# Expert stage: experts of eight tiles packed in one word, and the loop over tiles unrolled

## The edit

VectorE multiplies the row of experts by place values (1, 8, 64, ... again for each group of eight tiles), sums each group of eight, and writes nine integer words in place of 72 experts. TensorE and ScalarE load the nine words into registers at the start of the stage and get each expert with a shift and a mask. The loop over tiles is gone for all five engines: 72 tiles (and the five closing steps) are straight code. SyncE reads a tile's row before it waits for the tile's buffer, and waits for one table write instead of two. Eight memsets of place values are added at the kernel's start.

```diff
+                        for k in range(RING):
+                            dve.memset(place_values[:].rearrange("a (b k) -> a b k", k=RING)[:, :, k], float(1 << BITS * k))
...
                         dve.tensor_copy(tile_row[:], rows_of).then_inc(tiles_ready, 1)
-                        dve.tensor_copy(tile_expert[:], experts_of).then_inc(tiles_ready, 1)
-                        dve.wait_ge(table, 15)
+                        dve.tensor_tensor(placed_experts[:], experts_of, place_values[:], ALU.mult).then_inc(table, 1)
+                        dve.wait_ge(table, 16)
+                        dve.tensor_reduce(experts_by_word[:], placed_experts[:].rearrange("a (b k) -> a b k", k=RING),
+                                          AX_X, ALU.add).then_inc(table, 1)
+                        dve.wait_ge(table, 17)
+                        dve.tensor_copy(expert_words[:], experts_by_word[:]).then_inc(tiles_ready, 1)
...
             def tiles(eng, step):
 
-                for i in range(RING):
-                    step(i, i)
-                with eng.Fori(1, TILES // RING) as block_of:
-                    for k in range(RING):
-                        step(block_of * RING + k, k)
-                for i in range(TILES, TILES + DEPTH):
+                for i in range(TILES + DEPTH):
                     step(i, i % RING)
+
+            def read_words(eng):
+
+                return [eng.value_load(expert_words[0:1, b:b + 1], min_val=0, max_val=(1 << BITS * RING) - 1)
+                        for b in range(TILES // RING)]
+
+            def expert_in(words, j):
+
+                return (words[j // RING] >> (BITS * (j % RING))) & (E - 1)
...
                     def load(j, k):
+                        row = sp.value_load(tile_row[0:1, j:j + 1], min_val=0, max_val=TAIL)
                         if past(j, RING):
                             sp.wait_ge(y_ready, T * (j - RING) + T)
                             sp.nop(nofuse=True)
                             sp.wait_ge(ids_kept, j - RING + 1)
-                        row = sp.value_load(tile_row[0:1, j:j + 1] if isinstance(j, int) else
-                                            tile_row[0:1, bass.ds(j, 1)], min_val=0, max_val=TAIL)
...
-                    sp.wait_ge(tiles_ready, 2)
-                    for j in range(RING):
-                        load(j, j)
-                    with sp.Fori(1, TILES // RING) as block_of:
-                        for k in range(RING):
-                            load(block_of * RING + k, k)
+                    sp.wait_ge(tiles_ready, 1)
+                    for j in range(TILES):
+                        load(j, j % RING)
...
                     def output(j, k):
-                        e = pe.value_load(tile_expert[0:1, j:j + 1] if isinstance(j, int) else
-                                          tile_expert[0:1, bass.ds(j, 1)], min_val=0, max_val=E - 1)
+                        e = expert_in(words, j)
...
                     pe.wait_ge(tiles_ready, 2)
+                    words = read_words(pe)
...
                     def pick_w1(j, k):
-                        e = act.value_load(tile_expert[0:1, j:j + 1] if isinstance(j, int) else
-                                           tile_expert[0:1, bass.ds(j, 1)], min_val=0, max_val=E - 1)
+                        e = expert_in(words, j)
...
                     act.wait_ge(tiles_ready, 2)
+                    words = read_words(act)
```

More of the change, by code:

```diff
@@ L43, in build @@
     assert S == P and D == C * P and C == 3 and L == 2 and 2 * R == P and B % RING == 0 and CAP % P == 0
-    assert TILES % RING == 0 and TILES >= 2 * RING and E <= P
+    BITS = E.bit_length() - 1
+    assert TILES % RING == 0 and TILES >= 2 * RING and E <= P and E == 1 << BITS and BITS * RING <= 24
     ctx = ExitStack()
@@ L66, in build @@
         tile_row = sb("tile_row", [1, TILES], I32)
-        tile_expert = sb("tile_expert", [1, TILES], I32)
+        expert_words = sb("expert_words", [1, TILES // RING], I32)
         again = sb("again", [P, TILES, T], I32)
@@ L159, in build @@
             w2_spare_bottom = ring_sb(2, "w2_spare_bottom", [P, D], F32R)
+            place_values = sb("place_values", [1, TILES], F32, gnn_ctx)
+            placed_experts = sb("placed_experts", [1, TILES], F32, gnn_ctx)
+            experts_by_word = sb("experts_by_word", [1, TILES // RING], F32, gnn_ctx)
             per_tile = {}
```

## What the kernel has to compute

```
x = x + gnn(layernorm(x), adj)                      # two layers, all 128 samples
n = layernorm(x)                                    # 16384 tokens x 384
routes = argmax(softmax((n @ enc_w + enc_b) @ sw_w + sw_b))
h = gelu(n @ w1[routes] + b1[routes])               # 384 -> 64, own expert only
out = x + (h @ w2[routes] + b2[routes]) * route_prob_max
```

## The kernel as it stood

| what | value |
|---|---|
| median of 3 runs | 2115.87 us (2115.33 to 2116.46) |
| profiled execution, its own time | 2115.09 us |
| span of its trace | 2113.3 us |
| busy, whole span | PE 97%, DVE 82%, ACT 72%, POOL 67% |
| expert stage, first token load to last store | 1897.44 to 2110.02 us |
| in it, two stores per tile (L1600) | 144 of mean 1000 ns |
| in it, `row_ids` (L1590) | 72 of mean 231 ns |
| in it, matmuls L1450 / L1438 / L1463 / L1464 | 106.8 / 61.3 / 61.7 / 48.4 us busy |

### Its profile

One profiled execution on the slowest core, in us unless ns is written; L12 is line 12 of the kernel. 1 busy time (PEld: TensorE's weight loads), 2 busy tenths in 40 slices (PEclk: granted clock), 3 DMA queues, 4 the chain that ended last, 5 costly groups with the idle time before them and its releaser, 6 DMA issues. The chain is left out here.

```text
span 2113.3 us, 50215 instructions
## 1 busy us (share of the span) xinstructions
PE 2044.4 (97%) x12045; PEld 1900.5 (90%) x12046; DVE 1742.5 (82%) x5454; ACT 1521.7 (72%) x3901; POOL 1407.8 (67%) x3348
## 2 busy tenths in 40 slices
PE   5999999999999999999999999999999999949997
PEld 4999999999999999999999999999999999938996
DVE  5788888888888888888888888888888888758997
ACT  4777777777777777777777777777777777727785
POOL 2556666666666666666666666666666666646887
PEclk9999999999999999999999999999999999969999
DMA  7011111311111111111111111111111111027995
GB/s 198 23 36 45 45 48 44 108 57 47 43 51 51 44 50 51 51 43 47 48 46 44 51 48 42 51 51 46 48 51 51 43 48 47 30 68 243 276 296 186
DMA packets 94339, 153.20 MB, mean 72 GB/s; under 512 B 17622, under 2 KB 70876, under 8 KB 94083
## 3 DMA queue, kind: packets, MB, share of 16 engines
q1 hardware_dynamic: 75972, 99.61, 16.4%
q0 software_dynamic: 17408, 50.62, 6.2%
q10 hardware_dynamic: 704, 0.10, 0.0%
HBM read 96.11 MB, written 57.32 MB: 73 GB/s over the span
## 5 line engine op out<-in xcount | busy, mean ns | idle before, releaser
L419 PE MATMUL bank<-wT_hi,own_hi 128*128 128x384 f32 x1536 | 514.0, 335 | 1.6 <-ACT bank L628 1.6
L421 PE MATMUL bank<-wT_hi,own_lo 128*128 128x384 f32 x1536 | 514.5, 335 | 0.0
L420 PE MATMUL bank<-wT_lo,own_hi 128*128 128x384 f32 x1536 | 513.6, 334 | 0.0
L433 PE MATMUL bank<-own_hi 128*128 128x512 f32 x768 | 323.4, 421 | 5.6 <-ACT bank L642 5.5
L649 ACT ACTIVATE bank<-bank,sum_own 128x384 f32<-128x384 f32 x256 | 141.6, 553 | 233.1 <-issue 190.8
L435 PE MATMUL bank<-own_hi,own_lo 128*128 128x512 f32 x768 | 301.0, 392 | 0.0
L434 PE MATMUL bank<-own_lo,own_hi 128*128 128x512 f32 x768 | 300.0, 391 | 0.0
L419 PEld LDWEIGHTS bank<-wT_hi,own_hi 128*128 128x128 f32 x1536 | 288.9, 188 | 2.0 <-ACT bank L628 1.9
L420 PEld LDWEIGHTS bank<-wT_lo,own_hi 128*128 128x128 f32 x1536 | 288.8, 188 | 0.0
L421 PEld LDWEIGHTS bank<-wT_hi,own_lo 128*128 128x128 f32 x1536 | 288.8, 188 | 0.0
L1181 POOL TENSOR_TENSOR own_lo<-hT,own_hi 128x384 fp32r<-128x384 f32 x256 | 260.7, 1018 | 19.2 <-ACT own_hi L695 18.8
(11 more groups left out here) (210 smaller groups left out, 5780.7 us busy)
## 6 DMA issues: line engine op xcount, KB each, us to landing
tok<-buckets SPq DMA_DIRECT2D x72, 388.0 KB, 4.9
x_in<-in_x_dram SPq DMA_DIRECT2D x128, 192.0 KB, 2.6
x_res<-in_x_dram SPq DMA_DIRECT2D x128, 192.0 KB, 2.4
adj_in<-in_adj_dram SPq DMA_DIRECT2D x128, 64.0 KB, 2.6
buckets<-pads SPq DMA_DIRECT2D x9, 388.0 KB, 4.2
out_dram<-out_rows,row_ids POOLq DMA_INDIRECT x144
buckets<-rows,dest_words POOLq DMA_INDIRECT x128, 2.8
w_top<-in_L_ffn_w_dram SPq DMA_DIRECT2D x2, 768.0 KB
```

Source lines behind the costliest of these rows:

```text
L419: pe.matmul(o, hi, w_hi(l, m, c), start=False, stop=False, skip_group_check=True)
L420: pe.matmul(o, hi, w_lo(l, m, c), start=False, stop=False, skip_group_check=True)
L421: last = pe.matmul(o, lo, w_hi(l, m, c), start=False, stop=(c == C - 1), skip_group_check=True)
L433: pe.matmul(own_bank[:], hi, own_w_hi, start=False, stop=False, skip_group_check=True)
```

## On the chip

The edit hardly moved the run time (+0.18%).

Over 25 runs each, the changed kernel took 2119.19 us (2116.7 to 2123.56) and the kernel before 2115.84 us (2113.0 to 2120.09). The ratio is 1.0018, with a 95% interval of 1.0011 to 1.0024: slower by about 3.4 us. The profiled execution took 2117.34 us, with a span of 2115.6 us; before, 2115.09 and 2113.3 us.

The account below looks back on a forecast made before the run. The prediction took GpSimd to bound the last 213 us, at about 2.67 us a tile. Its terms, 0.8 + 0.6 - 0.2, made a gain of 1.2 us and a time of 2114.7 us, range 2112.2 to 2117.2.

Parts of the forecast that it names:

- the change acts on the last 213 us: Scope of the whole forecast: only the kernel's last 213 us were taken to be affected by the change.
- GpSimd sets the end, TensorE doesn't: Last 213 us: GpSimd, about 2.67 us a tile, is the tighter engine; TensorE's savings only lengthen its queue.
- TensorE's slow turn of 2.87 us: TensorE at eight loop turns: 2.87 us against 2.65 for a plain tile, some 2 us that straight code could return.
- GpSimd gains 0.8 us from its loop: GpSimd in the last 213 us: the loop's 0.1 us, eight times, is saved, a gain of 0.8 us.
- The 1.2 us stall on GpSimd, counted at one half: One GpSimd stall of 1.50 us where 0.30 is usual may not come back; half counted, 0.6 us gain.
- Table and words, 0.2 us at most: Before the stage's barrier: two more VectorE operations, mostly hidden, cost 0.2 us; nine word loads fit in a 3 us wait.
- The memsets at nothing: Kernel's start: the added memsets should hide behind the weight loads, so no cost was counted.
- The named way to a slower kernel, late fetches of straight code: GpSimd stalls 1.2 us for each of nine groups, adding 10.8 us, ending at 2125.9; slower by over 0.2%: 0.06.

## Looking back

### Why the prediction was wrong

The prediction said 2114.7 us, 1.2 us faster, and no change that counts. The kernel took 2119.2 us against 2115.8, ratio 1.0018 (1.0011 to 1.0024): slower, and outside the range of 2112.2 to 2117.2.

**The main cause is a loss outside the changed stage, and GpSimd held by VectorE inside it.** Three terms show in the traces. The largest is an address. The packed experts take 36 bytes in place of 288, and with the padding every tensor of the graph network moved down by 224 bytes. Between two fixed matmuls of that stage, 1364 us apart, some of TensorE's steps are 6 ns longer (72 of 192 of one kind, 2 ns on the mean), which makes 2.00 us. With the old addresses put back under the changed kernel the stretch took 1363.92 us, with tensors moved in the kernel before 1365.91 us, exactly as the kernel before (1363.91) and the changed one (1365.91). With the part of the stage ahead of that stretch it is 2.2 us.

The second term came with the eight memsets at the kernel's start. In the two kernels that have them, and in no other, the graph network took some 1.4 us more between 77 and 390 us, 0.9 us of it at 213 us, where VectorE stood idle for 0.44 us and its next operation then took 0.82 us beside one of GpSimd's, in place of 0.20. That the memsets bring it is argued: they are the only edit of the code that runs up to there, but none was run without the rest.

The third is that GpSimd's operations are held by VectorE: 3.3 us in the changed kernel's expert stage where it was 0.9 us, which made the stage 1.1 us longer in the traces (194.78 against 193.66 us from first to last store). With the loop unrolled alone the kernel took 3.5 us more than before (ratio 1.0017), with 6.3 us of such holding. With VectorE's normalise left out, unrolled and looped took 192.68 and 192.70 us from first to last store: the penalty is the holding, not the straight code.

The three, 2.2, 1.4 and 1.1 us, come to 4.7 us; the times gave 3.4, with 2.3 to 5.1 in the interval. So the terms are shown one by one in the traces, but their shares of the 3.4 us are not. The times do not rank them either: with the old addresses put back the ratio was still 1.0014 (1.0005 to 1.0023), and with the tensors moved alone it was 1.0008 (0.9999 to 1.0017).

**The step that failed: the change acts on the last 213 us.** It was read off the edited instructions. The edited allocations and the eight memsets were in the diff as well, and act on the other 1900 us: 2.2 and some 1.4 us, where the prediction had nothing.

**GpSimd sets the end, TensorE doesn't: right.** TensorE's slow turn of 2.87 us is gone (2.66 us a tile throughout), and the end did not come earlier; GpSimd stored for 8 us after the last combine, as before.

**GpSimd gains 0.8 us from its loop: the term with the wrong sign.** Eight tiles took 21.45 us, and 0.1 us of it was put down to the loop's turn, over 2.67 us a tile. The prediction's own lengths (two stores of 1.0, gaps of 0.30 and 0.16, `row_ids` of 0.23) add up to 2.69 us a tile and 21.52 for eight, so they left no turn to save; 2.67 comes out with the unheld `row_ids` of 0.21. There was hardly a turn in it: the unheld work is 191.5 us in the kernel before (193.66 less 0.94 held, less the 1.2 of one long gap) and 191.5 us in the changed one. In its place came 2.3 us more of holding. The prediction priced a GpSimd tile as a sum of fixed lengths, 1.0 + 0.30 + 1.0 + 0.16 + 0.23 us, and did not ask what VectorE runs at the same moment.

**The 1.2 us stall on GpSimd, counted at one half: a matter of the single trace.** A gap of 1.50 us stood in the profile of the kernel before, and none in the changed one. That gave the 1.2 us that hide half of the holding in the comparison of the two profiles. How often a run has such a gap isn't known; of the other nine traces one had gaps over 0.5 us, of 0.80 and 0.66.

**Table and words, 0.2 us at most: right. The memsets at nothing: wrong, as far as is known.** From the first operation of the table to the last, VectorE took 5.0 us and then 5.55; from the last scatter's end to the first token load it was 4.1 us in both. The eight memsets put matmul 0 only 0.16 us later, but the 1.4 us further on stand in the two kernels that have them alone.

**The named way to a slower kernel, late fetches of straight code, was not the way.** The changed stage brings in 31 pieces of code and the looped one 8, but without VectorE's normalise the same two counts, 31 and 8, made no difference (192.68 against 192.70 us). The Trainium skill says on the page "Runtime: NRT & Kernel Launch", section "Instruction fetch mechanics", that the next piece is brought in while the present one runs and that the cost is mostly hidden. The trace agrees, for this stage, with the two numbers before.

**What is left open.** It was not settled why the looped engines met so much less holding (0.9 us) than the straight ones (3.3 to 6.3). Slowing TensorE as the turns had slowed it brought only a part back (first to last store 196.58 us, from 197.89), and unrolling GpSimd alone gave 3.4 us of holding at an unchanged time (ratio 1.0001). Each of these is one trace. Why TensorE is slower at those addresses was not taken apart either, nor why VectorE stands still at 213 us behind the memsets.

### What to carry to other kernels

When a diff changes the size of a buffer, all buffers allocated after it move: compare stages that the diff doesn't touch between two fixed instructions, and put the old addresses back with an unused tensor before you look for a cause in the code. A few operations added far ahead can matter too: compare the untouched stages from their start, in several stretches. Price an engine that shares something with another by pairs of operations: a GpSimd store is 1.0 us alone and up to 1.45 us when VectorE's normalise runs during it. Taking idle time out of an engine that does not set the end can still slow the one that does, since it changes which of their operations meet.

### What the runs showed of the hardware

- TensorE's steps depend on where operands lie. Tensors moved by 224 bytes down or 288 bytes up cost the same 2.00 us in 8100 matmuls, and the repeat is exact: 1363.91 or 1363.92 us in all eight kernels with the tensors in the old place, 1365.91 in both with them moved.
- A loop of eight tiles is brought in once. After its first turns, from 1942 to 2100 us, the looped stage fetched nothing (8 pieces in the whole stage, the straight one 31 to 33), yet a turn cost TensorE some 0.2 us.
- The clock falls in the first 60 us without the change too. Windows view, 27 to 38 us, of the kernel with the loop unrolled alone, whose start is that of the kernel before to the letter, then of the kernel before without `n_rows`, whose start is the same too:

```profile
27.00:38.00 11.00, 9.03 (x36) 7.89 (x37) 2.13 (x10) 2.63 (x7) 4.30 (x26) 0.69 1.08 214
```

```profile
27.00:38.00 11.00, 8.40 (x43) 7.19 (x44) 2.25 (x10) 5.26 (x14) 4.55 (x26) 1.00 1.10 222
```

Up to 27 us TensorE had been busy 11.99 us in the first and 11.13 us in the second. The first was then granted 1.2 GHz from 27.8 to 34.6 us; the second kept 2.4 GHz. Matmul 2100 started at 390.58 us in the first and at 387.85 us in the second. So one profile against one other can differ by 2.7 us from the start alone; the changed kernel's profile had drawn the late start, and the kernel before the early one.
